# The second layer's attention: row maximum against a fixed shift, normalised probabilities against a division behind the sum

### What does this kernel compute?

```
def _layernorm(x, axis=-1, eps=1e-05):
    m = jnp.mean(x, axis=axis, keepdims=True)
    v = jnp.var(x, axis=axis, keepdims=True)
    return (x - m) / jnp.sqrt(v + eps)

def _L1_attn_ref(X):
    raw_weights = jnp.einsum('bnd,bmd->bnm', X, X)
    weights = jax.nn.softmax(raw_weights, axis=-1)
    y = jnp.einsum('bnm,bmd->bnd', weights, X).astype(jnp.float32)
    return y
...
h = h + _L1_attn_ref(_layernorm(h, axis=-1))
h = h + _L1_ffn_ref(_layernorm(h, axis=-1), L1_ffn_Wg, L1_ffn_W1, L1_ffn_b1, L1_ffn_W2, L1_ffn_b2)
```

### What was edited?

The scores stay in PSUM. ScalarE takes their exponential from there, with -64 as a fixed bias for every row. The exponentials are used as they are as the stationary operand of the value matmuls, since the matrix is symmetric. The values get a ninth extra column that is 1, so that column 136 of the product holds the row's sum. The division comes behind the product: VectorE takes the reciprocal of that column; for the first half it multiplies and adds the residual in one operation for each tile; for the second half ScalarE multiplies (one operation for each tile) and VectorE adds two tiles at once. The residual stays in SBUF, so that its identity matmuls and the later copy of the sum out of PSUM are gone. On TensorE the first half's value matmuls now stand ahead of the second half's scores, and the keep_busy behind the second half has 20 matmuls where it had 18. In the next layer norm the router's choice stands between the third and the fourth tile, and not behind the fourth.

```diff
--- before.py
+++ after.py
@@ -37,6 +37,9 @@
 CAP = L * 2 // E1
 SLOT = 2 * CAP
 XG = X + E1
+XZ = XG + 1
+
+SELF_SHIFT = -X / 2
 EPS = 1e-5
 E_CAP = float(np.exp(40.0))
 MASKED = -1000.0 * HD ** 0.5
...
@@ -120,6 +122,7 @@
         s_prob = sb(ctx, "s_prob", NT, L)
         ones = sb(ctx, "ones", P)
         ident_g = sb(ctx, "ident_g", XG)
+        self_shift = sb(ctx, "self_shift", 1)
         ident = cst[:, IDENT:IDENT + P]
 
 
@@ -168,11 +171,10 @@
 
 
         with ExitStack() as sec:
-            s_shift = sb(sec, "s_shift", NT, L)
-            s_pt = sb(sec, "s_pt", NT, L)
-            h2_g = sb(sec, "h2_g", NT, XG)
-            xn_g = sb(sec, "xn_g", NT, XG)
-            s_row = sb(sec, "s_row", 3, NT)
+            y_s = sb(sec, "y_s", TH, XG)
+            h_g = sb(sec, "h_g", NT, XG)
+            xn_g = sb(sec, "xn_g", NT, XZ)
+            s_recip = sb(sec, "s_recip", NT)
             x4t = sb(sec, "x4t", NT, P)
             choice = sb(sec, "choice", 4, NT, E1)
             crow = sb(sec, "crow", 3, NT)
@@ -191,6 +193,9 @@
 
         def tile_in_bank(t):
             return bank[2 + t // 2][:, t % 2 * XG:(t % 2 + 1) * XG]
+
+        def self_in_bank(t):
+            return bank[2 + t // 2][:, t % 2 * XZ:(t % 2 + 1) * XZ]
 
         def tiles_in_banks(c):
             return banks[:, 2 + 2 * c:4 + 2 * c, 0:2 * XG].rearrange("p b (t x) -> p b t x", t=2)
@@ -281,6 +286,7 @@
         @block.gpsimd
         def _(pool):
             pool.memset(mhalf[:], -0.5).then_inc(S["half_made"], 1)
+            pool.memset(self_shift[:], SELF_SHIFT).then_inc(S["shift_made"], 1)
             pool.memset(stats[:, :, :, 6:8], 0.0).then_inc(S["eps_group"], 1)
             pool.memset(stats[:, :, :, 8:9], P * EPS).then_inc(S["eps_group"], 1)
 
@@ -544,27 +550,19 @@
 
             for c in range(2):
                 act.wait_ge(S["ln_stats"], 2 * NT + (c + 1) * TH)
-                act.activation(h2_g[:, c * TH:(c + 1) * TH].rearrange("p (b t) x -> p b t x", t=2), tiles_in_banks(c), ACT.Copy)\
+                act.activation(h_g[:, c * TH:(c + 1) * TH].rearrange("p (b t) x -> p b t x", t=2), tiles_in_banks(c), ACT.Copy)\
                     .then_inc(S["h2_ready"], 1)
+            act.wait_ge(S["shift_made"], 1)
             for c in range(2):
                 copy_turned(4 + c, 6 + c, c)
-            for c in range(2):
                 tiles = slice(c * TH, (c + 1) * TH)
-                act.wait_ge(S["self_shift"], c + 1)
-                act.activation(s_prob[:, tiles], s_shift[:, tiles], ACT.Exp).then_inc(S["self_probs"], 1)
-            for c in range(2):
-                tiles = slice(c * TH, (c + 1) * TH)
-                act.wait_ge(S["self_turned"], c + 1)
-                act.activation(s_pt[:, tiles].rearrange("p t j -> p (t j)"), bank[c][:, 0:TH * L], ACT.Copy)\
-                    .then_inc(S["self_pt"], 1)
-            def copy_h3(c):
-                act.activation(h_b[:, c * TH:(c + 1) * TH].rearrange("p (b t) x -> p b t x", t=2),
-                               tiles_in_banks(c)[:, :, :, 0:X], ACT.Copy).then_inc(S["h3_ready"], 1)
-
-            act.wait_ge(S["ln_stats"], 3 * NT + TH)
-            copy_h3(0)
-            act.wait_ge(S["choice_shift"], 1)
-            copy_h3(1)
+                act.wait_ge(S["self_full"], c + 1)
+                act.activation(s_prob[:, tiles].rearrange("p t j -> p (t j)"), bank[c][:, 0:TH * L], ACT.Exp,
+                               bias=self_shift[:, 0:1]).then_inc(S["self_probs"], 1)
+            act.wait_ge(S["self_recip"], 2)
+            for t in range(TH, NT):
+                act.activation(y_s[:, t - TH], self_in_bank(t)[:, 0:XG], ACT.Copy, scale=s_recip[:, t:t + 1])\
+                    .then_inc(S["self_scaled"], 1)
 
             def high_tokens(c):
                 tiles = slice(c * TH, (c + 1) * TH)
@@ -885,38 +883,27 @@
                         last = mm(bank[c][b2 * L:(b2 + 1) * L, o:o + L], x4f[:, img], x4f[:, img], start=True, stop=True)
                 last.then_inc(S["self_full"], 1)
 
-            def residual(c):
-
+            def self_values(c):
+
+                pe.wait_ge(S["self_probs"], c + 1)
                 pe.wait_ge(S["h2_ready"], c + 1)
-                for b in range(2 * c, 2 * c + 2):
-                    mm(bank[2 + b][:, 0:2 * XG], ident, h2_g[:, 2 * b:2 * b + 2].rearrange("p t x -> p (t x)"),
-                       start=True, stop=False)
+                for t in range(c * TH, (c + 1) * TH):
+                    for b2 in range(2):
+                        rows = slice(b2 * L, (b2 + 1) * L)
+                        last = mm(self_in_bank(t)[rows], s_prob[rows, t], xn_g[rows, t], start=True, stop=True)
+                last.then_inc(S["self_y"], 1)
 
             keep_busy(5, 0)
             turn(2, 0, 6, xn_g[:, :, 0:X])
             keep_busy(2, 0)
             self_scores(0)
             turn(2, 1, 7, xn_g[:, :, 0:X])
+            pe.wait_ge(S["one_column"], 1)
+            self_values(0)
+            self_scores(1)
             keep_busy(2, 6)
-            self_scores(1)
-            residual(0)
-            residual(1)
-            for c in range(2):
-                pe.wait_ge(S["self_normed"], c + 1)
-                for t in range(c * TH, (c + 1) * TH):
-                    for b2 in range(2):
-                        rows = slice(b2 * L, (b2 + 1) * L)
-                        last = mm(bank[c][rows, t % TH * L:(t % TH + 1) * L], s_prob[rows, t], ident[rows, rows],
-                                  start=True, stop=True)
-                last.then_inc(S["self_turned"], 1)
-            for c in range(2):
-                pe.wait_ge(S["self_pt"], c + 1)
-                for t in range(c * TH, (c + 1) * TH):
-                    for b2 in range(2):
-                        rows = slice(b2 * L, (b2 + 1) * L)
-                        last = mm(tile_in_bank(t)[rows], s_pt[rows, t], xn_g[rows, t], start=False, stop=t % 2 == 1)
-                last.then_inc(S["self_y"], 1)
-            keep_busy(18, 6)
+            self_values(1)
+            keep_busy(20, 6)
             pe.wait_ge(S["choice"], 3)
             pe.transpose(bank[3][0:NT * E1, 0:P], choice[:, 2].rearrange("p t e -> p (t e)"), ident)\
                 .then_inc(S["choice_turned"], 1)
@@ -1260,55 +1247,53 @@
                     dve.bn_stats(stats[:, k, t, 0:6], tile_in_bank(t)[:, 0:X]).then_inc(S["ln_stats"], 1)
                 norm_moments(k, c)
 
-            for c in range(2):
-                dve.wait_ge(S["acc_turned"], c + 1)
-                bank_stats(2, c)
+            dve.wait_ge(S["acc_turned"], 1)
+            bank_stats(2, 0)
+            dve.wait_ge(S["acc_turned"], 2)
+            dve.memset(xn_g[:, :, XG:XZ], 1.0).then_inc(S["one_column"], 1)
+            bank_stats(2, 1)
             for c in range(2):
                 dve.wait_ge(S["h2_ready"], c + 1)
-                norm_apply(2, c, tile_in_bank, to=xn_g)
-
-            def self_front(c):
-
-                tiles = slice(c * TH, (c + 1) * TH)
-                sc = bank[c][:, 0:TH * L].rearrange("p (t j) -> p t j", t=TH)
-                dve.wait_ge(S["self_full"], c + 1)
-                link(dve.reduce_max(s_row[:, 0, tiles], sc, AX.X))
-                dve.tensor_tensor(s_shift[:, tiles], sc, s_row[:, 0, tiles].unsqueeze(2).broadcast_to([P, TH, L]), ALU.subtract)\
-                    .then_inc(S["self_shift"], 1)
-
-            def self_norm(c):
-                tiles = slice(c * TH, (c + 1) * TH)
-                dve.wait_ge(S["self_probs"], c + 1)
-                link(dve.reduce_sum(s_row[:, 1, tiles], s_prob[:, tiles], AX.X))
-                link(dve.reciprocal(s_row[:, 2, tiles], s_row[:, 1, tiles]))
-                dve.tensor_tensor(s_prob[:, tiles], s_prob[:, tiles], s_row[:, 2, tiles].unsqueeze(2).broadcast_to([P, TH, L]),
-                                  ALU.mult).then_inc(S["self_normed"], 1)
-
-            self_front(0)
-            self_front(1)
+                norm_apply(2, c, tile_in_bank, to=xn_g[:, :, 0:XG])
+
             link(dve.memset(st[0:NT * E1, 1], 1.0))
-            self_norm(0)
-            self_norm(1)
-            for c in range(2):
+
+            def self_recip(c):
+
                 dve.wait_ge(S["self_y"], c + 1)
-                bank_stats(3, c)
-
+                z = banks[:, 2 + 2 * c:4 + 2 * c, 0:2 * XZ].rearrange("p b (t x) -> p b t x", t=2)[:, :, :, XG:XZ]
+                dve.reciprocal(s_recip[:, c * TH:(c + 1) * TH].rearrange("p (b t x) -> p b t x", b=2, x=1), z)\
+                    .then_inc(S["self_recip"], 1)
 
             def h3_tile(t):
-                return tile_in_bank(t)[:, 0:X]
-
-            def by_bank(v):
-                return v.rearrange("p (b t) e -> p b t e", t=2)
-
-            cl = banks[:, 2:6, 0:2 * XG].rearrange("p b (t x) -> p b t x", t=2)[:, :, :, X:XG]
-            dve.wait_ge(S["h3_ready"], 1)
-            link(dve.reduce_max(crow[:, 0].rearrange("p (b t) -> p b t", t=2), cl, AX.X))
```

(33 more changed lines are left out.)

### Where does the old version spend its time?

One profiled execution on the slowest core, in us unless ns is written; L12 is line 12 of the kernel. 1 busy time (PEld: TensorE's weight loads), 2 busy tenths in 40 slices (PEclk: granted clock), 3 DMA queues, 4 the chain that ended last, 5 costly groups with the idle time before them and its releaser, 6 DMA issues.

```text
span 223.5 us, 4353 instructions
## 1 busy us (share of the span) xinstructions
PE 205.6 (92%) x1538; PEld 158.1 (71%) x1543; DVE 158.9 (71%) x364; ACT 132.4 (59%) x233; POOL 78.3 (35%) x75
## 2 busy tenths in 40 slices
PE   7998999998657999999999999999999889789993
PEld 2456676776557888778888888888888566379973
DVE  4378473688898589968777777777786867894323
ACT  5167657878557587676767676767662332554520
POOL 0006980025246011962535353535342303470000
PEclk9999999999999999999999999999999999999998
DMA  6999405948670000043323332320200000000003
GB/s 177 339 344 299 187 0 123 209 97 161 128 235 0 3 0 0 16 182 74 115 71 121 80 108 76 112 90 5 92 3 0 0 4 0 0 3 0 0 3 94
DMA packets 28066, 19.84 MB, mean 89 GB/s; under 512 B 23696, under 2 KB 25040, under 8 KB 27920
## 3 DMA queue, kind: packets, MB, share of 16 engines
q1 hardware_dynamic: 28048, 19.61, 30.8%
HBM read 15.90 MB, written 3.70 MB: 88 GB/s over the span
## 4 chain that ended last, share of the span: by engine, by line
PE 73%; DVE 13%; DMA 4%; ACT 4%; issue 3%; POOL 1%; SPq 1%; DVEq 0%
PE banks L611 17%; PE banks L613 16%; PE banks L612 16%; PE banks L625 4%; PE banks L963 3%; PE banks L721 3%; PE banks L635 2%; DMA rel_sb<-rel_dram 2%; PE banks L619 2%; PE banks L985 2%; PE banks L772 2%; PE banks L865 1%; DMA comb_dram<-comb_t 1%; DVE stats L1260 1%; DVE onehot L1343 1%
## 5 line engine op out<-in xcount | busy, mean ns | idle before, releaser
L504 ACT ACTIVATE banks<-banks,b 128x512 f32<-128x512 f32 x64 | 40.3, 662 | 17.0 <-PE banks L613 14.7
L1186 DVE TENSOR_TENSOR hid_lo<-banks,hid_hi 128x512 fp32r<-128x512 f32 x64 | 40.9, 679 | 0.0
L1195 DVE CAST hid_hi<-banks 128x512 fp32r<-128x512 f32 x32 | 21.9, 684 | 14.7 <-ACT banks L504 14.7
L319 POOL TENSOR_TENSOR w_lo<-raw,w_hi 128x1024 fp32r<-128x1024 f32 x8 | 19.2, 2402 | 25.1 <-ACT w_hi L515 24.2
L337 POOL TENSOR_TENSOR acc<-acc,scaled 128x512 f32<-128x512 f32 x15 | 19.5, 1297 | 18.9 <-DVE scaled L1235 18.8
L611 PE MATMUL banks<-xt_hi,w_hi 128*128 128x512 f32 x64 | 25.7, 401 | 0.0
L611 PE MATMUL banks<-hid_hi,w_hi 128*128 128x512 f32 x64 | 25.4, 397 | 0.2 <-DVE scaled L1235 0.2
L613 PE MATMUL banks<-xt_hi,w_lo 128*128 128x512 f32 x64 | 25.5, 398 | 0.0
L613 PE MATMUL banks<-hid_hi,w_lo 128*128 128x512 f32 x64 | 25.3, 396 | 0.0
L612 PE MATMUL banks<-hid_lo,w_hi 128*128 128x512 f32 x64 | 25.3, 395 | 0.0
L612 PE MATMUL banks<-xt_lo,w_hi 128*128 128x512 f32 x64 | 25.3, 395 | 0.0
(11 more groups left out here) (204 smaller groups left out, 425.2 us busy)
## 6 DMA issues: line engine op xcount, KB each, us to landing
raw<-moe SPq DMA_DIRECT2D x8, 512.0 KB, 4.9
comb_bc<-comb_dram SPq DMA_DIRECT2D x8, 512.0 KB, 4.4
m<-moe SPq DMA_DIRECT2D x1, 2060.0 KB, 8.7
rel_dram<-pos_sb SPq DMA_DIRECT2D x8, 256.0 KB, 3.1
rel_sb<-rel_dram SPq DMA_DIRECT2D x16, 128.0 KB, 3.5
x_in<-x_cols SPq DMA_DIRECT2D x2, 512.0 KB, 6.3
rel_dram<-pads SPq DMA_DIRECT2D x4, 256.0 KB, 6.9
qw<-qkv_w SPq DMA_DIRECT2D x1, 768.0 KB, 8.5
```

Source lines behind the costliest of these rows:

```text
L319: pool.tensor_tensor(w_lo[j][:], raw[j][:], w_hi[j][:].bitcast(F32), ALU.subtract)\
L504: act.activation(bank[ft][:], bank[ft][:], ACT.Silu, bias=b1[j][:, ft:ft + 1]).then_inc(S["silu"], 1)
L1186: dve.tensor_tensor(hid_lo[:, c, ft], bank[ft][:], hid_hi[:, c, ft].bitcast(F32), ALU.subtract)\
L1195: dve.tensor_copy(hid_hi[:, c, 2 * pair + 1], bank[2 * pair + 1][:]).then_inc(S["h_hi"], 1)
```

### What were the times without the change?

| | before |
|---|---|
| median of 3 runs | 224.99 us (224.42 to 225.12) |
| the profiled execution's own time | 225.37 us |
| its span in the trace | 223.5 us |
| busy: TensorE, VectorE, ScalarE, GpSimd | 205.6, 158.9, 132.4, 78.3 us |
| 174 to 182 us (layer norm, turn, scores), busy TensorE / VectorE / ScalarE | 6.94 / 5.72 / 2.68 us of 8 |
| 182 to 186 us (softmax, turn, values) | 3.47 / 2.15 / 0.95 us of 4 |
| 186 to 191 us (next layer norm, router) | 4.41 / 4.86 / 1.97 us of 5 |
| 191 to 199.6 us (choice of tokens, gather) | 6.72 / 8.08 / 4.78 us of 8.6 |

### Faster or slower?

Change in run time: -0.53%.

| | before | with the change |
|---|---|---|
| median (7 runs each) | 224.59 us (224.31 to 225.12) | 223.65 us (223.26 to 224.90) |
| ratio, with its 95% interval | 1 | 0.9947 (0.9927 to 0.9967) |
| span of the profiled execution | 223.5 us | 222.1 us |
| its own time | 225.37 us | 224.90 us |

The kernel became faster by 0.53%, which is 1.2 us of 224.59 us (0.7 to 1.6 us by the interval). The ratio is formed from the executions and is not the quotient of the two medians; these differ by 0.94 us (0.9958), which lies inside the same interval. The last two rows are single executions, so their difference is no measure of the change.

A forecast was written before the change was run, and what follows sets the result against it. The prediction took a chain of short dependent steps, not an engine's throughput, to set the time where the change acts. With 1.7 us less on that path, 225.0 us became 223.3 us, range 222.5 to 224.4 us.

The forecast's parts named there:

- The chain of the attention: From the end of the second half's scores to the end of its moments: 5.4 us against 7.13, 1.7 us less.
- the value matmuls: On TensorE, in the new chain behind the second half's exponential: predicted to take 0.95 us.
- the exponential with its handovers: On ScalarE, in the new chain behind the second half's scores: the exponential was predicted to take 0.42 us.
- the reciprocal with its handovers: In the new chain behind the value matmuls: predicted to take about 0.3 us.
- the statistics and moments: On VectorE: 1.2 us for the first half while ScalarE scales the other, and 1.2 us for the last ones.
- the adds: The two residual adds, twice as wide as a tile: predicted to take about 0.9 us.
- The second half's scores were pushed back: On TensorE, the first half's value matmuls stand ahead of these scores: predicted to delay them by about 0.4 us.
- The ones column: The extra column of ones in the values: predicted to add 0.1 us.
- The router's choice: Follows three normalised tiles, not four, worth 0.3 us, but waits for GpSimd's power, and one tile follows: 0.1 us counted.
- the rest of the chain follows unchanged: Behind the terms counted up to the router's choice: the remaining chain was predicted to keep its time.
- The strongest way to the other side: TensorE idles 2.3 us behind the fillers, its clock halves for 4 us of expert matmuls: about 227 us. Slower: chance 0.07.

### Why was the prediction right in time, and which step failed?

The main cause of the measured outcome: the shorter chain of the attention and the router behind it saves 1.89 us (16.51 us before, 14.62 us after, from the second half's statistics to the end of the router's choice), and a new collision of VectorE with GpSimd takes 0.73 us of it back. The rest, 1.16 us, agrees with the measured gain of 1.2 us (0.7 to 1.6 us). Of the 1.89 us, 1.64 us lie between the end of the second half's scores and the end of its moments and 0.29 us between there and the end of the choice; ahead of the scores it became 0.04 us longer.

- **The chain of the attention was sized well.** The step was: from the end of the second half's scores to the end of its moments 5.4 us where there were 7.13 us. The new chain is counted from the point where those scores would have ended without the matmuls put ahead of them. This point, 180.83 us before, lies at 180.65 us in the changed kernel, since its second turned copy starts 0.18 us earlier (179.29 against 179.47 us). From there to 186.14 us it is 5.49 us. Single terms were off and largely cancelled, which is luck: the value matmuls take 1.18 us and not 0.95 us; the exponential with its handovers takes 0.57 us (181.06 to 181.63 us) and not 0.42 us; the reciprocal with its handovers takes 0.21 us and not 0.3 us; the statistics and moments take 1.06 and 1.09 us and not 1.2 us each; the adds take 0.97 us and not 0.9 us. The 0.95 us were misread: the old chain counts them from the end of the turn (184.72 us), but the first value matmul had started at 184.56 us, and the first half's 16 took 1.12 us. The second half's scores were pushed back by 0.41 us, as said (181.06 against 180.65 us). The ones column, counted with 0.1 us, cost nothing that shows: the four statistics around it take 0.88 us (174.40 to 175.28 us) where they took 0.89 us.
- **What carried it.** The prediction counted the new chain as a whole and gave no part its share. In the old kernel, leaving out the turn of the probabilities alone shortened the stretch from the second half's statistics to the first expert matmul by 1.48 us, and the fixed shift alone by 0.53 us. Without the turn, the 1.58 us between the scaling of the first half and its first value matmul are down to 0.06 us. The shift alone gives little because the turn then waits for eight residual matmuls on TensorE (the first half is scaled at 180.30 us, the turn starts at 182.51 us). Both were measured in the old kernel, so they need not add up to what they are worth together; what the division behind the product and the other place of the choice give by themselves was not tried.
- **The router's choice.** The step was a gain of 0.1 us. It was 0.29 us: from the end of the moments to the end of the choice 2.88 us (186.14 to 189.02) where it was 3.17 us (187.96 to 191.13). The choice now starts 0.09 us after GpSimd's power has ended (187.31 us), where it waited before for the fourth tile on VectorE, long after the power (189.05 us).
- **The failed step: "the rest of the chain follows unchanged".** It did not. From the choice to the first expert matmul it is 9.19 us where it was 8.46 us, a loss of 0.73 us that the prediction put at nothing. The last tile of the layer norm, which now reads the residual from SBUF, took 1.32 us in place of 0.40 us, held up by a subtraction on GpSimd that runs for 1.27 us. Two runs show it. With GpSimd made to wait until VectorE had written its tiles, the way was 8.45 us. In the old kernel, with the source of the last two tiles switched from PSUM to a copy in SBUF and nothing else, it grew to 9.20 us, and the whole kernel took 1.0030 (1.0016 to 1.0045) of its time. 223.3 us was forecast from 225.0 us, a ratio of 0.9924, and the ratio measured is 0.9947 (0.9927 to 0.9967), a gain of 1.2 us in place of 1.7 us. That the time still came within the range of 222.5 to 224.4 us is in part luck: the missing term is smaller than the 1.1 us that the range leaves above the forecast, the choice gave 0.19 us more than was counted, and the kernel before was itself 0.4 us faster in this comparison (224.59 us).
- **The strongest way to the other side did not happen.** The step was that an idle stretch of TensorE behind the fillers might bring its granted clock down to 1.2 GHz for the experts. TensorE stood idle from 187.21 to 189.07 us, 1.86 us where 2.3 us were feared. The windows of the changed kernel (from and to, length, busy time and instructions of TensorE, its weight loads, VectorE, ScalarE, GpSimd, then the granted clock, the DMA share and GB/s) show no fall from 2.4 GHz:

```profile
186.00:190.00 4.00, 2.14 (x11) 0.89 (x10) 3.75 (x16) 1.16 (x3) 1.92 (x2) 1.00 0.00 0
190.00:198.00 8.00, 5.73 (x35) 3.82 (x33) 7.53 (x25) 4.50 (x7) 5.47 (x6) 1.00 0.00 0
198.00:222.10 24.10, 19.94 (x137) 18.11 (x138) 9.09 (x17) 7.80 (x18) 0.27 (x1) 1.00 0.08 22
```

The Trainium skill describes the collision of VectorE with GpSimd on its page "SBUF — State Buffer", section "Who interferes with whom": VectorE and GpSimd share one pair of SBUF ports, a tensor_scalar can enter a mode that uses this pair when its operands meet further conditions, and whoever starts first holds the pair for its whole instruction while the other "fully blocks". The trace agrees: 1.32 us for the tile that met GpSimd's subtraction, 0.34 us for its neighbours, and 0.40 us without any delay for a tile from PSUM beside the same subtraction.

### What carries over to other kernels?

When a change moves an operand from PSUM to SBUF, look at every VectorE instruction that now reads it and at what GpSimd runs beside it, even if the instruction itself gets shorter: here 0.40 us became 0.34 us alone and 1.32 us beside GpSimd. Where such an instruction stands ahead of the next link of the chain, let GpSimd start behind it. Read what a part is worth with the engines' order in mind: in the old kernel two VectorE passes taken out of each half gave only 0.53 us while TensorE still had eight matmuls ahead of the turn. And when the start of the kernel varies by 0.8 us, measure a change of 1 us between two marks inside the trace as well as by the whole time: here the two traces of the changed kernel agree to 0.02 us in the stretch, while their spans differ by 1.8 us.

### What did the runs show of the hardware?

GpSimd's layer norm power, a tensor_tensor on 4 elements a partition, holds up VectorE much less than its length suggests. The timeline of the changed kernel:

```profile
184.16 1.01 POOL L298 TENSOR_TENSOR rstd<-mv,mhalf 128x4 f32<-128x4 f32 x1 [7.49 <-DVE mv L1061]
184.25 0.79 DVE L1283 TENSOR_TENSOR h_g<-y_s,h_g 128x272 f32<-128x272 f32 x2 [0.17 <-issue]
...
186.21 1.09 POOL L298 TENSOR_TENSOR rstd<-mv,mhalf 128x4 f32<-128x4 f32 x1 [1.04 <-DVE mv L1061]
...
186.41 0.85 DVE L1071 TENSOR_SCALAR xn<-h_g,mv,rstd 128x128 f32<-128x128 f32 x3
```

VectorE's adds with two inputs in SBUF start 0.09 us behind one power and take 0.44 us each, beside 0.42 us for the scaling of 256 elements in the old kernel (182.56 us, GpSimd idle). Three tiles from SBUF start 0.20 us behind the other power and take 0.85 us, as much as the next three at 187.54 us, where GpSimd is idle. The subtraction on 512 elements held up one tile until its 1.27 us were over. By the Trainium skill's page "SBUF — State Buffer", section "Who interferes with whom", an instruction of GpSimd that started first would block both for its whole length; for this power on few elements the measurement says otherwise, and it decides. What makes the difference was not tried.
